# A decoder kernel's fp32 token products issued as four 32-column products, with shorter planned times

## The chip, the cores and the metric

The kernel runs on one core of one Trainium2 chip. The time is the device time of one execution in microseconds (us). A core has a matrix engine, TensorE (PE in the rows; PEld is its loading of the stationary operand), VectorE (DVE), ScalarE (ACT), GpSimd (POOL) and a queue engine, SyncE (SP), which issues most DMA transfers. Each engine works through its own program in order and waits on semaphores. Products are accumulated in PSUM, in eight banks.

## What is computed

A decoder of two layers on x of shape (2, 1024, 256) and a context of shape (2, 154, 192), each layer being self-attention, cross-attention and a mixture of eight experts (top 2) with 16 heads of 16:

```python
x = _layernorm(x + _L0_attn_ref(x, ...), axis=-1)      # ALiBi, half the heads forward, half backward
x = _layernorm(x + _L0_xattn_ref(x, ctx_768, ...), axis=-1)
x = _layernorm(x + _L0_ffn_ref(x, ...), axis=-1)
x = _layernorm(x + _L1_attn_ref(x, ...), axis=-1)
x = _layernorm(x + _L1_xattn_ref(x, ctx_768, ...), axis=-1)
x = _layernorm(x + _L1_ffn_ref(x, ...), axis=-1)       # latent attention, then experts
```

The products that the change touches are those with weights of 256 columns (query, key, value, latent and output projections), all in fp32: `x @ Wq`, `x @ Wk`, `x @ Wv`, `out @ Wf` and the like, over 2048 tokens.

## The kernel before

The program is a sequence of stages with a barrier between them (`stage_done`). Token stages t0 to t7 do everything that is per token; between them stand the attention stages (at0, xa0, at1, xa1, mla) and the expert stages. t7 has no TensorE work.

A token stage handles 16 tiles of 128 tokens as 8 pairs. For a pair p of a stage that follows attention ("proj"): `stage_rows` on ScalarE copies the attention output, `pe_tra` transposes it (L1094, 4 transposes), `act_att` copies that out of PSUM, `pe_prj` multiplies by the output weights (L1102, 4 products with 256 moving columns), VectorE adds the residual and takes moments, GpSimd makes the reciprocal deviation, VectorE normalises, `pe_trx` transposes again (L1112), `act_xts` copies that out. Then come the units of the next projection, `pe_unit`: kinds "qk" and "latent" (L1132, 2 products with 512 columns), "klat" (L1135, 1 product with 512), "vlat" (L1140, 2 with 256), "v" (L1146, 4 with 256), and "logits" (L1151, with 8 columns). A q or k unit is then split into three bf16 parts: `act_first`, `dve_unit`, `act_second`, `pool_third`, and `store_unit` on SP writes it to DRAM (L873). When the first units are stored, the SP step "ahead" loads them back for the attention stage that follows (L687 for cross-attention), and TensorE already does the first row maxima of that stage ("early": L1562 with L1565, or L1662; and "emove", L1574 or L1671) inside the token stage. Stage t0 also holds the context's keys (L1398) and values (L1409, and L1415 with 26 stationary columns).

In what order each engine does these steps is not written by hand. `make_plan` gives each step an engine, a duration in us, a lag and what it needs; `list_order` makes a list schedule of them, repeats it 150 times with shifted priorities, and keeps the order whose planned end is earliest. The durations decide the order only; all real waiting is by semaphores.

An fp32 product shows as two records on PE and two weight loads on PEld. A transpose shows as one. In the attention stages `pe_values` (L1823) already issues four products with 32 stationary columns each, one for each head of a group, whose results go to PSUM partitions 0 to 31, 32 to 63, 64 to 95 and 96 to 127.

Of the kernel before, what the change touches and what calls it, by code (L numbers as in the profile page):

```python
# [31 lines left out]
P = 128  # L32
# [449 lines left out]
def build_decoder(nc, a, out):  # L482
    stack = ExitStack()
    with stack:  # L484
# [113 lines left out]
        x_rows = dram("x_rows", (T, D))  # L598
        y_rows = dram("y_rows", (1 + 2 * T + NSLOT, D))

        stage_done = sem("stage_done")
        stages = []

# [117 lines left out]
        def token_stage(name, wn, source, norm, rms, outs, w, x_out=True, h_rows=None, final=False,  # L721
# [37 lines left out]
            def make_plan():  # L759
# [11 lines left out]
                for p in range(n_pairs if has_in else 0):  # L771
                    if source == "proj":
                        task("ACT", "rows", p, 0.6, 0.15, ("tra", p - 4))
                        task("PE", "tra", p, 0.55, 0.2, ("rows", p), ("att", p - 2))
                        task("ACT", "att", p, 0.6, 0.15, ("tra", p), ("prj", p - 4))
                        task("PE", "prj", p, 1.75, 0.2, ("att", p), ("add", p - 2))
                    else:
                        task("SP", "load", p, 1.0, 5.0 if p < 4 else 3.5, ("add", p - 4))
                    task("DVE", "add", p, 0.75 if source == "proj" else 1.9, 0.15, ("prj", p), ("load", p),
                         (normed if not norm else "norm", p - 4), ("more", p - 4))  # L780
                    task("DVE", "moments", p, 1.25, 0.15, ("add", p), ("square", p - 4))
                    if norm:
                        if source == "proj":
                            task("POOL", "spread", p, 1.05, 0.2, ("moments", p))
                        else:
                            task("ACT", "root", p, 0.35, 0.15, ("moments", p))
                            task("DVE", "shift", p, 0.45, 0.15, ("root", p), ("norm", p - 4))
                        task("DVE" if source == "proj" else "ACT", "norm", p, 0.85, 0.15, ("spread", p), ("shift", p))
                    if rms is not None:
                        if norm:  # L790
                            task("DVE", "again", p, 1.25, 0.15, ("norm", p), ("rms", p - 4))
                        task("POOL", "square", p, 2.0, 0.2, ("again" if norm else "moments", p))
                        task("DVE", "rms", p, 1.1, 0.15, ("square", p), ("trx", p - 4))
                    if x_out == "add":
                        task("POOL", "more", p, 1.25, 0.2, ("add", p))
                    if units:
                        task("PE", "trx", p, 0.55, 0.2, (normed, p), ("xts", p - 2))
                        task("ACT", "xts", p, 0.65, 0.15, ("trx", p), ("unit", half_end(p // 2 - 2) - 1))
                    if between_sp:
                        task("ACT", "keep", p, 0.6, 2.0, (normed, p))  # L800
                    if final:
                        task("SP", "final", p, 0.5, 2.0, ("norm", p))
                for u, (kind, o, f, part, half) in enumerate(units):
                    needs = [("xts", 2 * half + 1), ("xin", half), ("evict", u - n_work)]
                    if kind in ("klat", "vlat"):
                        needs.append(("latent", list(lats)[half]))
                    task("PE", "unit", u, {"klat": 0.9, "vlat": 0.9, "logits": 1.6}.get(kind, 1.75), 0.2, *needs)
                    if kind == "latent":
                        task("ACT", "latent", u, 0.65, 0.15, ("unit", u), ("unit", half_end(half - 2) - 1))
                        task("DVE", "evict", u, 0.1, 0.1, ("latent", u))  # L810
# [286 lines left out]
            def pe_prj(pe, p):  # L1097
                pe.wait_ge(t("att"), p + 1)
                wait(pe, t("r"), p - 1)
                for u in (2 * p, 2 * p + 1):  # L1100
                    for c in range(DC):
                        last = nc.tensor.matmul(bank[2 + p % 2][:, (u % 2) * D:(u % 2) * D + D], att[:, u % TPB, c, :],  # L1102
                                                wo[:, c, :], start=(c == 0), stop=(c == DC - 1))
                last.then_inc(t("prj_ps"), 1)

            def pe_trx(pe, p):
# [11 lines left out]
            def pe_unit(pe, u):  # L1118
# [10 lines left out]
                if kind in ("qk", "latent"):  # L1129
                    for c in range(DC):  # L1130
                        m = mat[:, c, :] if kind == "latent" else mat[:, c, f * P:f * P + P]
                        last = nc.tensor.matmul(ps[:, :], m, xt[:, c, :], start=(c == 0), stop=(c == DC - 1))  # L1132
                elif kind == "klat":
                    pe.wait_ge(t("lat"), half + 1)
                    last = nc.tensor.matmul(ps[:, :], mat[:, 0, f * P:f * P + P], lat[:, half % 2, :],  # L1135
                                            start=True, stop=True)
                elif kind == "vlat":
                    for n in range(2):
                        at0 = (part % 2) * 256 + n * P
                        last = nc.tensor.matmul(ps[:, n * D:n * D + D], lat[:, half % 2, at0:at0 + P], mat[:, 0, :],  # L1140
                                                start=True, stop=True)
                elif kind == "v":
                    for n in range(2):
                        at0 = (part % 2) * 256 + n * P
                        for c in range(DC):
                            last = nc.tensor.matmul(ps[:, n * D:n * D + D], xt[:, c, at0:at0 + P], mat[:, c, :],  # L1146
                                                    start=(c == 0), stop=(c == DC - 1))
                elif kind == "logits":
                    for n in range(4):
                        for c in range(DC):  # L1150
# [178 lines left out]
        class ContextPart:  # L1329
# [14 lines left out]
            def tasks(self, task):  # L1344
                task("DVE", "cclear", 0, 4.5, 0.15)
                for n in range(len(self.kunits)):
                    task("PE", "ckey", n, 1.1, 0.2, ("cload", 0), ("cbias", n - 2))
                    task("DVE", "cbias", n, 0.5, 0.15, ("ckey", n), ("cthird", n - 2))
                    task("ACT", "cfirst", n, 0.5, 0.15, ("cbias", n), ("cstore", n - 2))
                    task("DVE", "crest", n, 0.5, 0.15, ("cfirst", n))  # L1350
# [1 line left out]
                    task("POOL", "cthird", n, 0.8, 0.2, ("csecond", n))  # L1352
                    task("SP", "cstore", n, 1.8, 3.0, ("cthird", n))
                for n, (l, b, kb) in enumerate(self.vunits):
                    task("PE", "cvalue", n, 1.3 if kb else 0.9, 0.2, ("ckey", 0), ("cmove", n - 2))
                    task("DVE", "cmove", n, 0.6, 0.15, ("cvalue", n), ("cclear", 0), ("cbias", 0))

            def load(self, sp):
# [32 lines left out]
            def pe_keys(self, pe, n):  # L1391
# [3 lines left out]
                    pe.wait_ge(t("in"), 32)  # L1395
                wait(pe, t("u"), n - 1)
                for c in range(2):
                    last = nc.tensor.matmul(bank[n % 2][:, 0:self.n_tok],  # L1398
                                            w_ctx[l]["wk"][0:self.rows[c], c, f * P:f * P + P],
                                            ct[0:self.rows[c], c, :], start=(c == 0), stop=(c == 1))  # L1400
                last.then_inc(t("k_ps"), 1)

            def pe_values(self, pe, n):
# [2 lines left out]
                k0 = b * SC + kb * P  # L1406
                if kb == 0:
                    for c in range(2):
                        last = nc.tensor.matmul(bank[2 + n % 2][:, 0:D], ct[0:self.rows[c], c, k0:k0 + P],  # L1409
                                                w_ctx[l]["wv"][0:self.rows[c], c, :], start=(c == 0), stop=(c == 1))  # L1410
                else:
                    for h in range(HG):
                        for c in range(2):
# [1261 lines left out]
```

## Time and profile before

| | us |
|---|---|
| device time of three runs | 2170.81, 2182.7, 2184.18 (median 2182.7) |
| the profiled execution | 2172.1 |
| its span, first to last instruction | 2170.4 |
| PE busy | 1930.5 (89%), 10990 records |
| PEld busy | 1005.9 (46%) |
| DVE busy | 1280.8 (59%) |
| ACT busy | 1014.8 (47%) |
| POOL busy | 483.2 (22%) |
| TensorE clock granted, mean | 0.937 of full |

The busy shares are averages over stages with different limits. What a change in the token stages does has to be read in those stages: which engine waits there, and for whom. A timeline row gives its start in us from the span's start, then its length, which for a group of matmuls includes the tail of the last one; how fast matmuls follow each other is read from the starts of two rows that follow on each other without a wait.

### The profile page before, as it was taken

How to read it: one execution, taken by the hardware profiler on the slowest of the kernel's cores; microseconds unless marked ns; L12 is line 12 of the kernel's file. 1: busy time of each engine (PE TensorE's matmuls, PEld its weight loads, DVE VectorE, ACT ScalarE, POOL GpSimd, SP SyncE). 2: the span in 40 equal slices, each digit the busy share in tenths (PEclk: the TensorE clock that was granted, in tenths of full speed). 3: DMA queues.
4: the chain of work that ended last, by engine and by line, in shares of the span. 5: the costliest groups of instructions: out<-in, count | busy, mean ns of one | idle time of the engine just before them, and what ended most of it. 6: DMA issues, size and time to landing. Idle time of an engine off the chain costs nothing. (4 is left out here: it accounts for less than half of the span.)

```text
span 2170.4 us, 32928 instructions
## 1 busy us (share of the span) xinstructions
PE 1930.5 (89%) x10990; PEld 1005.9 (46%) x10991; DVE 1280.8 (59%) x2297; ACT 1014.8 (47%) x1953; POOL 483.2 (22%) x854
## 2 busy tenths in 40 slices
PE   7799999787699999968999999988887999977993
PEld 4344445333566666634222223253453444465662
DVE  4678874686612222257888888556586778553114
ACT  2266665576111111133666666754543666632333
POOL 2211104323132222112000000232352010033441
PEclk9899999898699999989999999998997999978997
DMA  7554304410811000035311112055045333051214
GB/s 185 131 114 64 61 5 89 105 31 31 330 48 32 31 29 31 29 115 128 60 31 30 30 31 30 1 130 107 10 97 105 49 48 60 2 194 44 65 63 134
DMA packets 98871, 157.90 MB, mean 73 GB/s; under 512 B 31415, under 2 KB 78839, under 8 KB 93559
## 3 DMA queue, kind: packets, MB, share of 16 engines
q1 hardware_dynamic: 86898, 131.55, 26.5%
q0 software_dynamic: 7488, 20.46, 3.0%
q10 hardware_dynamic: 4352, 4.20, 0.6%
q8 instruction: 74, 1.21, 0.3%
q14 instruction: 59, 0.48, 0.1%
HBM read 110.44 MB, written 44.72 MB: 71 GB/s over the span
## 5 line engine op out<-in xcount | busy, mean ns | idle before, releaser
L1859 ACT ACTIVATE arena<-psum 128x512 f32<-128x512 f32 (+1 forms) x1120 | 574.8, 593 | 334.0 <-PE psum L1805 227.8
L1604 DVE TENSOR_REDUCE arena<-psum 128x1 f32<-128x1024 f32 (+3 forms) x352 | 400.5, 1172 | 92.1 <-PE psum L1562 66.6
L1562 PE MATMUL psum<-arena 96*128 96x512 bf16 (+7 forms) x1280 | 356.9, 363 | 32.4 <-DVE arena L1590 12.4
L1805 PE MATMUL psum<-arena 99*128 99x512 bf16 (+7 forms) x1280 | 366.6, 354 | 10.2 <-ACT arena L1859 6.5
L1590 DVE CUSTOM_DVE_ANT_0 arena<-psum,arena 128x640 bf16<-128x640 f32 (+3 forms) x256 | 249.5, 1021 | 52.8 <-PE psum L1562 40.0
L1823 PE MATMUL psum<-arena 128*32 128x512 f32 (+3 forms) x2560 | 279.5, 538 | 0.9 <-ACT arena L1859 0.9
L2316 PE MATMUL psum<-arena 128*128 x780 | 269.6, 493 | 1.7 <-ACT arena L2370 1.1
L1562 PEld LDWEIGHTS psum<-arena 96*128 96x128 bf16 (+1 forms) x1280 | 101.3, 100 | 263.3 <-issue 99.2
L1805 PEld LDWEIGHTS psum<-arena 99*128 99x128 bf16 (+1 forms) x1280 | 124.8, 99 | 180.2 <-ACT arena L1859 83.1
L2420 DVE COPY arena<-psum 128x640 f32<-128x640 f32 (+1 forms) x78 | 59.3, 760 | 252.2 <-PE psum L2326 252.2
L2335 PE MATMUL psum<-arena 128*128 (+1 forms) x780 | 189.1, 384 | 2.1 <-DVE arena L2423 1.2
L2316 PEld LDWEIGHTS psum<-arena 128*128 128x128 f32 x780 | 143.5, 192 | 81.6 <-issue 24.0
L1620 POOL CAST arena<-arena 32x128 bf16<-32x128 f32 x48 | 13.5, 282 | 742.8 <-DVE arena L1611 742.8
L2335 PEld LDWEIGHTS psum<-arena 128*128 128x128 f32 (+1 forms) x780 | 138.7, 189 | 30.5 <-issue 16.0
L1132 PE MATMUL psum<-arena 128*128 128x512 f32 x240 | 123.4, 654 | 16.4 <-DMA arena<-in_xT 9.4
L2229 POOL DMA_INDIRECT arena<-x_rows,arena x78 | 75.8, 972 | 233.1 <-PE psum L2304 197.6
L1678 DVE TENSOR_REDUCE arena<-psum 128x4 f32<-128x616 f32 x128 | 99.9, 796 | 46.8 <-PE psum L1662 46.4
L2413 DVE TENSOR_TENSOR arena<-arena,psum 128x704 f32<-128x704 f32 x39 | 34.7, 891 | 155.3 <-PE psum L2316 155.3
L2265 POOL DMA_INDIRECT y_rows<-arena x78 | 77.0, 987 | 158.9 <-ACT arena L2387 158.6
L1823 PEld LDWEIGHTS psum<-arena 128*32 128x32 f32 x2560 | 61.2, 109 | 107.0 <-issue 67.4
L2014 ACT ACTIVATE arena<-psum 128x512 f32<-128x512 f32 x160 | 92.5, 602 | 31.0 <-PE psum L1952 29.4
L1808 PE MATMUL psum<-arena 128*128 128x128 bf16 x512 | 98.5, 221 | 0.0
(207 smaller groups left out, 2353.2 us busy)
## 6 DMA issues: line engine op xcount, KB each, us to landing
arena<-k_parts SPq DMA_DIRECT2D x144, 128.0 KB
q_halves<-arena SPq DMA_DIRECT2D x80, 192.0 KB, 2.9
arena<-q_halves SPq DMA_DIRECT2D x40, 384.0 KB, 4.9
arena<-in_L_ffn_up SPq DMA_DIRECT2D x8, 1408.0 KB, 17.8
arena<-q_halves SPq DMA_DIRECT2D x40, 256.0 KB, 5.4
k_parts<-arena SPq DMA_DIRECT2D x48, 192.0 KB, 3.1
arena<-in_L_ffn_down SPq DMA_DIRECT2D x9, 1024.0 KB, 13.9
arena<-y_rows SPq DMA_DIRECT2D x32, 256.0 KB, 4.1
```

Source lines behind the costliest of these rows:

```text
L1132: last = nc.tensor.matmul(ps[:, :], m, xt[:, c, :], start=(c == 0), stop=(c == DC - 1))
L1562: last = nc.tensor.matmul(dst[:, base + lo:base + hi], q[0:rows, qh, h, qb % 4 * P:qb % 4 * P + P], k[0:rows, h, key0 + lo:key0 + hi], sta ...
L1590: last = nc.vector.tensor_tensor_reduce(out=self.unread[:, turn % 2, n_h * width:n_h * width + width], in0=src[:, n_h * pitch:n_h * pitch ...
L1604: nc.vector.tensor_reduce(dst, src, AX.X, ALU.max).then_inc(t("taken"), 1)
L1678: nc.vector.tensor_reduce(dst, src, AX.X, ALU.max).then_inc(t("taken"), 1)
L1805: last = nc.tensor.matmul(b[:, at0:at0 + width], kk[0:rows, h, kb * P:kb * P + P], q[0:rows, qh, h, c0:c1], start=True, stop=diag is None)
L1808: last = nc.tensor.matmul(b[:, at0 + diag - c0:at0 + diag - c0 + P], identb, mask_right if at.modes[g] == "bwd" else mask_left, start=Fals ...
L1823: last = nc.tensor.matmul(bank[o_bank][32 * h:32 * h + 32, c0:c1], v_st[g % 2][:, kb, h, :], probs[k % at.ahead][:, h, c0:c1], start=first ...
L1859: nc.scalar.activation(probs[k % at.ahead][:, heads[0]:heads[-1] + 1, c0:c1], bank[st_bank[no % 3]][:, 0:len(heads) * width].rearrange("p ...
L2014: nc.scalar.activation(place(j, tile), src, ACT.Exp, scale=QSCALE).then_inc(t("p"), 1)
L2316: last = nc.tensor.matmul(bank[2 * w + hf][:, 0:half], xT[:, s, c, :], wu[:, ds(e, 1), c, w, hf * half:hf * half + half].rearrange("p o f ...
L2335: last = nc.tensor.matmul(bank[7][:, 0:D], hT[0:fw[f], s, f, :], w2[f][0:fw[f], ds(e, 1), :].rearrange("p o d -> p (o d)"), start=(f == 0) ...
```

## The change

A helper `by_columns` issues one product as four, one for each 32 of the 128 stationary columns, each to its own 32 PSUM partitions, with the same moving operand. It is used in `pe_prj`, in the units "qk", "latent", "klat", "vlat" and "v", and for the context's keys and its first 128 values' rows. Transposes, logits and the early maxima stay as they were. The planned durations of those steps go down by about two fifths to a half, and the orders of all engines in the token stages are made anew from them.

```diff
+        def by_columns(out, lhsT, rhs, start, stop):
+
+            for r in range(0, P, 32):
+                last = nc.tensor.matmul(out[r:r + 32], lhsT[:, r:r + 32], rhs, start=start, stop=stop)
+            return last
...
-                        task("PE", "prj", p, 1.75, 0.2, ("att", p), ("add", p - 2))
+                        task("PE", "prj", p, 1.0, 0.2, ("att", p), ("add", p - 2))
...
-                    task("PE", "unit", u, {"klat": 0.9, "vlat": 0.9, "logits": 1.6}.get(kind, 1.75), 0.2, *needs)
+                    task("PE", "unit", u, {"klat": 0.5, "vlat": 0.5, "logits": 1.6}.get(kind, 1.0), 0.2, *needs)
...
-                        last = nc.tensor.matmul(bank[2 + p % 2][:, (u % 2) * D:(u % 2) * D + D], att[:, u % TPB, c, :],
-                                                wo[:, c, :], start=(c == 0), stop=(c == DC - 1))
+                        last = by_columns(bank[2 + p % 2][:, (u % 2) * D:(u % 2) * D + D], att[:, u % TPB, c, :],
+                                          wo[:, c, :], start=(c == 0), stop=(c == DC - 1))
...
-                        last = nc.tensor.matmul(ps[:, :], m, xt[:, c, :], start=(c == 0), stop=(c == DC - 1))
+                        last = by_columns(ps[:, :], m, xt[:, c, :], start=(c == 0), stop=(c == DC - 1))
...
-                    task("PE", "ckey", n, 1.1, 0.2, ("cload", 0), ("cbias", n - 2))
+                    task("PE", "ckey", n, 0.7, 0.2, ("cload", 0), ("cbias", n - 2))
...
-                    task("PE", "cvalue", n, 1.3 if kb else 0.9, 0.2, ("ckey", 0), ("cmove", n - 2))
+                    task("PE", "cvalue", n, 1.3 if kb else 0.55, 0.2, ("ckey", 0), ("cmove", n - 2))
```

TensorE's program in stage t1 before, from the sixth projection to the first maxima. The L1132 x2 in the second row is the second unit, L1102 x4 one pair's projection, L1112 and L1094 x4 one pair's transposes, L1662 x8 two of the early maxima of the cross-attention.

```order
L1102 MATMUL psum<-arena 128x256 x4
L1132 MATMUL psum<-arena 128x512 x2
L1112 MATMUL psum<-arena 128x128 x4
L1132 MATMUL psum<-arena 128x512 x4
L1112 MATMUL psum<-arena 128x128 x4
L1094 MATMUL psum<-arena 128x128 x4
L1102 MATMUL psum<-arena 128x256 x8
L1132 MATMUL psum<-arena 128x512 x4
L1112 MATMUL psum<-arena 128x128 x4
L1662 MATMUL psum<-arena 128x154 x8
```

The same place after, from the first unit on. All products by columns stand on the helper's line L604: 32x512 x8 is one unit (the second unit is the first of the three in x24), 32x256 x16 one pair's projection; L1118 is the transpose before the units, L1667 the maxima.

```order
L604 MATMUL psum<-arena 32x512 x8
L604 MATMUL psum<-arena 32x256 x16
L1118 MATMUL psum<-arena 128x128 x8
L604 MATMUL psum<-arena 32x256 x16
L604 MATMUL psum<-arena 32x512 x24
L1118 MATMUL psum<-arena 128x128 x8
L604 MATMUL psum<-arena 32x512 x16
L1118 MATMUL psum<-arena 128x128 x8
L1667 MATMUL psum<-arena 128x154 x8
```

What moved: the second unit stood behind 6 of the 8 projections, with 4 units, 2 projections and the transposes of four pairs between itself and the first L1662; now it stands behind all 8 projections, with 4 units and the transposes of four pairs between itself and L1667.

SP's queue in the same stage, before and then after: x2 is one unit's store, the rows of L687 (L693 after) are the step "ahead", which loads what TensorE's first maxima read.

```order
L873 DMA q_halves<-arena 64x3x512 x6
L687 DMA arena<-q_halves 48x2x2048
L687 DMA arena<-q_halves 32x2x2048
L687 DMA arena<-q_halves 16x2x2048
L873 DMA q_halves<-arena 64x3x512 x2
```

```order
L879 DMA q_halves<-arena 64x3x512 x4
L693 DMA arena<-q_halves 48x2x2048
L693 DMA arena<-q_halves 32x2x2048
L693 DMA arena<-q_halves 16x2x2048
L879 DMA q_halves<-arena 64x3x512 x6
```

What moved: the load stood behind three stores and now stands behind two, those of the two units that it reads.

## Rows read from the trace of the kernel before

**Rows 1.** Windows of t0 to t6: length, busy PE PEld DVE ACT POOL (records), clock.

```profile
5.00:82.00 77.00, 68.57 (x263) 37.17 (x263) 39.43 (x85) 25.05 (x41) 21.48 (x24) 0.98 0.68 160
342.00:396.00 54.00, 43.09 (x189) 30.16 (x189) 29.11 (x73) 22.39 (x40) 18.11 (x30) 0.88 0.57 131
537.00:575.00 38.00, 33.71 (x192) 30.96 (x192) 20.58 (x67) 13.02 (x24) 7.41 (x16) 0.82 0.98 382
950.00:1032.00 82.00, 64.36 (x200) 32.75 (x201) 60.87 (x125) 34.32 (x65) 19.45 (x20) 0.87 0.52 133
1418.00:1466.00 48.00, 38.62 (x189) 26.50 (x189) 29.16 (x72) 22.43 (x40) 17.53 (x29) 0.99 0.64 150
1564.00:1648.00 84.00, 68.83 (x267) 40.82 (x265) 58.45 (x145) 34.61 (x61) 38.65 (x72) 0.93 0.41 101
1905.00:1944.00 39.00, 34.81 (x196) 31.34 (x194) 24.04 (x66) 13.36 (x24) 20.27 (x40) 0.82 0.70 270
```

**Rows 2.** Timeline of PE in t1: start, length, group, what it waited for.

```profile
344.44 1.09 PE L1094 MATMUL psum<-arena 128*128 128x128 f32 x8 [1.62 <-ACT arena L1001]
...
359.09 1.88 PE L1132 MATMUL psum<-arena 128*128 128x512 f32 x4
360.81 0.60 PE L1112 MATMUL psum<-arena 128*128 128x128 f32 x4
...
365.56 0.60 PE L1112 MATMUL psum<-arena 128*128 128x128 f32 x4
...
380.68 1.18 PE L1662 MATMUL psum<-arena 96*128 96x154 bf16 x8 [2.88 <-DMA arena<-q_halves]
...
387.07 1.88 PE L1132 MATMUL psum<-arena 128*128 128x512 f32 x4
```

**Rows 3.** Groups of PE by line and shape: busy, mean ns; idle and releaser.

```profile
L1132 PE MATMUL psum<-arena 128*128 128x512 f32 x240 | 123.4, 654 | 16.4 <-DMA arena<-in_xT 9.4 <-ACT arena L1029 2.9 <-DVE arena L1275 2.8
L1102 PE MATMUL psum<-arena 128*128 128x256 f32 x320 | 78.7, 395 | 2.5 <-ACT arena L1009 2.5
```

**Rows 4.** Timeline of PE in t0, behind context products of 64 rows.

```profile
22.05 1.99 PE L1132 MATMUL psum<-arena 128*128 128x512 f32 x4
23.87 1.89 PE L1146 MATMUL psum<-arena 128*128 128x256 f32 x8
25.61 1.39 PE L1398 MATMUL psum<-arena 128*128 128x308 f32 x4
```

**Rows 5.** Timeline of PE in at0, around two steps of four 32-column products.

```profile
301.63 0.38 PE L1805 MATMUL psum<-arena 105*128 105x512 bf16 x1
301.94 1.92 PE L1823 MATMUL psum<-arena 128*32 128x512 f32 x16
303.80 0.83 PE L1562 MATMUL psum<-arena 102*128 102x512 bf16 x4
```

**Rows 6.** Timeline of PEld for the same two steps.

```profile
302.40 0.13 PEld L1823 LDWEIGHTS psum<-arena 128*32 128x32 f32 x4 [0.30 <-ACT arena L1859]
302.83 0.13 PEld L1823 LDWEIGHTS psum<-arena 128*32 128x32 f32 x4 [0.30 <-issue]
```

**Rows 7.** Timeline of POOL in t1: the second unit's third part.

```profile
368.06 1.09 POOL L948 TENSOR_TENSOR arena<-arena 128x512 bf16<-128x512 f32 x1 [0.91 <-ACT arena L1049]
```

**Rows 8.** Timeline of SP in t1: the step "ahead".

```profile
373.55 1.42 SPq L687 DMA_DIRECT2D arena<-q_halves x3
```

**Rows 9.** Timeline of PE in t4.

```profile
1441.69 1.04 PE L1094 MATMUL psum<-arena 128*128 128x128 f32 x8
...
1456.16 0.69 PE L1662 MATMUL psum<-arena 96*128 96x154 bf16 x8 [1.35 <-DMA arena<-q_halves]
```

**Rows 10.** Timeline of PE in at0: a fast group of 32-column products.

```profile
317.22 0.86 PE L1823 MATMUL psum<-arena 128*32 128x256 f32 x16
318.01 0.39 PE L1805 MATMUL psum<-arena 105*128 105x512 bf16 x1
```

**Rows 11.** Window of at0, columns as in rows 1.

```profile
335.70:341.00 5.30, 5.26 (x69) 3.09 (x64) 1.38 (x3) 3.95 (x9) 0.76 (x2) 1.00 0.00 0
```

More of the change, by code:

```diff
@@ L1131, in pe_unit @@
                         m = mat[:, c, :] if kind == "latent" else mat[:, c, f * P:f * P + P]
-                        last = nc.tensor.matmul(ps[:, :], m, xt[:, c, :], start=(c == 0), stop=(c == DC - 1))
+                        last = by_columns(ps[:, :], m, xt[:, c, :], start=(c == 0), stop=(c == DC - 1))
                 elif kind == "klat":
                     pe.wait_ge(t("lat"), half + 1)
-                    last = nc.tensor.matmul(ps[:, :], mat[:, 0, f * P:f * P + P], lat[:, half % 2, :],
-                                            start=True, stop=True)
+                    last = by_columns(ps[:, :], mat[:, 0, f * P:f * P + P], lat[:, half % 2, :], start=True, stop=True)
                 elif kind == "vlat":
@@ L1139, in pe_unit @@
                         at0 = (part % 2) * 256 + n * P
-                        last = nc.tensor.matmul(ps[:, n * D:n * D + D], lat[:, half % 2, at0:at0 + P], mat[:, 0, :],
-                                                start=True, stop=True)
+                        last = by_columns(ps[:, n * D:n * D + D], lat[:, half % 2, at0:at0 + P], mat[:, 0, :],
+                                          start=True, stop=True)
                 elif kind == "v":
@@ L1145, in pe_unit @@
                         for c in range(DC):
-                            last = nc.tensor.matmul(ps[:, n * D:n * D + D], xt[:, c, at0:at0 + P], mat[:, c, :],
-                                                    start=(c == 0), stop=(c == DC - 1))
+                            last = by_columns(ps[:, n * D:n * D + D], xt[:, c, at0:at0 + P], mat[:, c, :],
+                                              start=(c == 0), stop=(c == DC - 1))
                 elif kind == "logits":
@@ L1397, in pe_keys @@
                 for c in range(2):
-                    last = nc.tensor.matmul(bank[n % 2][:, 0:self.n_tok],
-                                            w_ctx[l]["wk"][0:self.rows[c], c, f * P:f * P + P],
-                                            ct[0:self.rows[c], c, :], start=(c == 0), stop=(c == 1))
+                    last = by_columns(bank[n % 2][:, 0:self.n_tok],
+                                      w_ctx[l]["wk"][0:self.rows[c], c, f * P:f * P + P],
+                                      ct[0:self.rows[c], c, :], start=(c == 0), stop=(c == 1))
                 last.then_inc(t("k_ps"), 1)
@@ L1408, in pe_values @@
                     for c in range(2):
-                        last = nc.tensor.matmul(bank[2 + n % 2][:, 0:D], ct[0:self.rows[c], c, k0:k0 + P],
-                                                w_ctx[l]["wv"][0:self.rows[c], c, :], start=(c == 0), stop=(c == 1))
+                        last = by_columns(bank[2 + n % 2][:, 0:D], ct[0:self.rows[c], c, k0:k0 + P],
+                                          w_ctx[l]["wv"][0:self.rows[c], c, :], start=(c == 0), stop=(c == 1))
                 else:
```

## Prediction

> **What bounds the kernel now.** I began with the page's busy shares and its 40 slices, which say that TensorE is near 90% busy on the whole, then cut out the seven token stages with the window view, since nothing else changes [rows 1]. The reader should see in each window how much of it PE fills: 43.1 of 54.0 us in t1, 33.7 of 38 in t2, 38.6 of 48 in t4, 34.8 of 39 in t6, and less in t0 (68.6 of 77), t3 (64.4 of 82) and t5 (68.8 of 84), whose windows also hold the first loads and, in t3 and t5, a DVE that is 60.9 and 58.5 us busy. Then the timeline of PE in t1 [rows 2]: from 344.44 on group follows group; the one wait of over half a us is 2.88 us at 380.68, for the q halves that the step "ahead" loads back. So in t1, t2, t4 and t6 TensorE sets the end, and what the change does to its own pace goes straight into the time. In t3 and t5 part of it falls into waits.
>
> **What the array does for a product by columns.** Before: from 359.09 to 360.81 one unit, 2 products of 128x512 in 4 records, takes 1.72 us, 0.43 a record [rows 2]; with 256 columns 8 records take 1.74 us, 0.22 each [rows 4]. After, the same work is 4 x 2 products with 32 stationary columns. The trace has this form already, in at0: 8 products of 128x512 with 32 columns, 16 records, start at 301.94 and the next line starts at 303.80 [rows 5]. The weight loads show the beat inside: the loads come in fours, 302.40 and then 302.83 [rows 6]. So four records run side by side, and four take 0.43 us. But a 32-column product also has two records, so four products, which are one whole product now, take 2 x 0.43 = 0.86 us, exactly what the one 128-column product takes. The four strips were already all at work in the 128-column product; splitting a full product into strips makes nothing free. I take the array time of every changed product as unchanged. The planned 1.0 us for a projection or a unit is then wrong and 1.75 was right (1.72 and 1.74 measured).
>
> **What each switch costs.** From bf16 products with 128 columns to 32-column ones, 301.63 to 301.94 is 0.31 us, where 512 bf16 columns need half of an fp32 record's 0.43, so 0.10 is added; the first four take 0.46 (301.94 to 302.40) and not 0.43; at the end, from the last four's start (302.83 + 0.43 = 303.26) to 303.80 is 0.54, 0.11 more [rows 5, 6]. What runs in fp32 with 128 columns behind such a drain starts 0.10 us slow for 512 columns (22.05 to 23.87 is 1.82 against 1.72) [rows 2, 4]; for transposes, whose loads are shorter, I take 0.03. One run of products by columns between other work thus costs 0.10 + 0.03 + 0.11 + about 0.02 = 0.25 us. The built order has 59 such runs: t0 4, t1 9, t2 6, t3 12, t4 8, t5 14, t6 6. In t0 something comes back: its context products switch array shapes already, and each of about 16 restarts costs 0.03 instead of 0.10, so -1.1 against +0.8: -0.3 us. t2 and t6, 6 runs each: +1.5 each, +3.0. t3: the first 3 runs stand where PE waits for the pairs' rows, 9 count, +2.2. t5: 6 of 14 fall into waits for DVE, 8 count, +2.0.
>
> **What the new order costs in t1 and t4.** There the load "ahead" decides. In t1 the second unit ends at 365.56, its third part on POOL at 369.15 (368.06 + 1.09) [rows 7], the load is issued at 373.55 [rows 8], and the maxima start at 380.68 [rows 2]: 15.1 us from the unit's end. In the new order that unit has two more projections (2 x 1.74) and one more pair's transposes (0.44) ahead of it, and some five and a half runs (1.4): it ends near 365.56 + 5.3 = 370.9. The load no longer stands behind a third store; the landing of its own two stores still comes first, so this wins little; I take 0.3. The maxima then start near 385.7, 5.0 later. TensorE has only some 9 us of work meanwhile and waits about 5.7 us instead of 2.88. Behind it one pair's transposes less are left (in this clock 0.9), so t1 ends +4.1. The last units' store, and the barrier behind it, follow as before. In t4 the second unit ends at 1441.69 and the maxima start at 1456.16, 14.5 us [rows 9]; in its new order one projection, two pairs' transposes and 1.4 of switches more are ahead of it, +4.0 to +4.1. The wait there was 1.35 us, and the eight records behind it took 0.69 [rows 9]; in t1, behind 2.88 us, they took 1.18 [rows 2], as the granted clock was lower: 0.88 for that window against 0.99 in t4 [rows 1]. With a wait of about 4 us I add 0.7 for this: +4.8.
>
> **Sum.** 4.1 + 4.8 + 3.0 + 2.2 + 2.0 - 0.3 = +15.8 us, on the profiled execution's 2172.1: 2187.9. That execution lies 10.6 below the median of three, 2182.7; the four times known form two pairs, near 2171 and near 2183. I put the forecast in the middle, 2187.9 + 6 = 2194. Nearly nothing hides the drains in t1, t2, t4, t6; were all of them hidden everywhere, 8.9 us remain, from the loads.
>
> **Rivals.**
>
> *A, the products do halve, as the new durations say.* The 240 records of L1132 and 320 of L1102 have 123.4 and 78.7 us busy [rows 3], 202 together; half is 101, on top of the drains: 2194 - 101, about 2093. For it: only that four records run side by side. Against it: rows 5 and 6. The Trainium skill ("TensorEngine Tiling (Array Packing)", Tiling Modes and Performance Considerations) promises up to 4x for column tiling when the stationary side has 32 columns or fewer, and a drain at a change of mode; by its speedup the time would be far lower, but here the stationary side has 128. Chance 0.03.
>
> *B, the new order is a better one (not slower).* One mechanism: more independent work stands between dependent steps, so waits of TensorE in t3 and t5 close. Idle there is 17.6 and 15.2 us of the windows [rows 1]. If a third closes, -11, and if the earlier load in t1 and t4 wins 3 us each, the sum is about -1: near 2177. It decides for "not slower" from 16 us of closed waits, for faster by over 1% from 38, more than those two stages have. For it: shorter durations in the plan put more steps in between. Against it: the plan is now wrong where the old one was right. Chance 0.10.
>
> *C, TensorE's queue can't deliver the records.* A product is now four times as many instructions. With 512 columns a matmul and its load come every 0.107 us, with 256 every 0.054, for 1984 pairs (248 products x 8). Bounds: 16 records in 0.79 us, 0.049 each [rows 10], so no cost, against 69 records in 5.30, 0.077 each [rows 11], so 1984 x 0.023 = +46, of which perhaps four fifths count: 2194 + 37 = 2231. I take nothing, as the short row is nearest in form, but it may have been fed from a full queue, and a stage's run is longer. The Trainium skill ("TensorE: Matmul & The Clock Gate", Part 1) states about 62 ns per matmul where the sequencer's program decodes them, which would be an estimated +16 us here. Chance 0.14.
>
> *D, long stretches of column products are granted the half clock.* At 1.2 GHz each would take twice as long, well over +50 us. In at0, where such records run among others, the window stood at clock 1.00 [rows 11]. Chance 0.03.
>
> **How the numbers follow.** Forecast 0.70, A 0.03, B 0.10, C 0.14, D 0.03. The forecast's own range is +5 to +30 on its base, 2177 to 2212. For 8 in 10 I take 2177 to 2224: left out are A, D, the lower half of B and the upper part of C. One per cent, 22 us, is about what can be told from no change here. Slower by over 1% than 2182.7 (over 2204.5): a quarter of the forecast's chance, most of C, and D, together 0.33. Faster by over 1%: A and a part of B, 0.06. Within: 0.61.
>
> **What would show it.** Line L604 in groups of four records 0.43 us apart (0.22 for 256 columns), a unit still 1.7 us from start to next start; 0.1 us more at each change of form; the wait for the q halves at L1667 near 6 us in t1 and 4 in t4; PE's clock a little lower behind it. Groups of 256 columns more than 0.24 us apart would mean C; a unit near 0.9 us, A; waits of PE in t3 and t5 much shorter, B. The forecast is wrong if the second unit's data come back earlier than 15 us behind its end, or if DVE and ACT, whose orders were made anew too, hold TensorE up elsewhere.

## The result and the profile after

The changed kernel took 2201.5 us, median of four runs (2195.5 to 2210.3), against 2177.4 for the kernel before on the same chip (four runs, 2170.8 to 2184.2). The ratio is 1.0114, 95% interval 1.0057 to 1.0170: slower, by 24 us. The profiled execution has a span of 2193.8 us against 2170.4, 23.4 more. The rows of the page of after on engines and on the new line:

```profile
span 2193.8 us, 37536 instructions
PE 1935.8 (88%) x13294; PEld 946.6 (43%) x13295; DVE 1282.3 (58%) x2297; ACT 1015.5 (46%) x1953; POOL 482.8 (22%) x854
L604 PE MATMUL psum<-arena 128*32 128x256 f32 (+1 forms) x3072 | 255.3, 478 | 25.3 <-DMA arena<-in_xT 9.5
```

PE is busy 5 us longer, of 23. The rest is time in which it waits. Nothing has halved: the products that now stand on L604 were busy 261 us before (L1132, L1102, L1135, L1140, L1146, L1398 and L1409 together), and are busy 255 us now. The windows of t0 to t6, as [rows 1]:

```profile
3.00:79.00 76.00, 65.74 (x742) 25.99 (x743) 38.82 (x85) 24.53 (x41) 22.66 (x31) 0.99 0.71 171
340.00:398.00 58.00, 44.88 (x473) 21.77 (x473) 28.98 (x70) 22.68 (x40) 18.01 (x30) 0.86 0.53 123
539.00:577.00 38.00, 33.84 (x384) 23.61 (x384) 19.47 (x63) 13.33 (x24) 7.59 (x16) 0.90 0.98 381
953.00:1035.00 82.00, 64.53 (x577) 22.47 (x577) 59.49 (x122) 34.27 (x64) 18.55 (x20) 0.86 0.50 123
1425.00:1482.00 57.00, 41.84 (x474) 21.43 (x475) 29.36 (x71) 22.79 (x40) 17.46 (x29) 0.93 0.57 137
1577.00:1664.00 87.00, 69.30 (x744) 29.35 (x744) 58.76 (x145) 33.87 (x60) 38.00 (x69) 0.95 0.40 94
1924.00:1967.00 43.00, 37.41 (x386) 26.87 (x384) 23.07 (x64) 13.24 (x24) 20.25 (x40) 0.82 0.64 245
```

In t1 PE is busy 1.8 us longer than before in a window longer by 4 us, in t4 3.2 us longer in one longer by 9. For a fair comparison I cut the trace of each kernel at the last record of one attention or expert stage and the first score or expert record of the next. Between these marks, in us (t2 and t6 with the routing behind them); the last row is all attention and expert stages together and the end:

| | before | predicted | after | e1 columns, old order | e2 whole, new order | e12 whole, new durations, other draw |
|---|---|---|---|---|---|---|
| t0 | 81.6 | -0.3 | -2.8 | 0.0 | -3.5 | -1.9 |
| t1 | 55.3 | +4.1 | +5.9 | -1.4 | +2.6 | +1.9 |
| t2 | 63.5 | +1.5 | +0.8 | +0.9 | -1.8 | -0.7 |
| t3 | 91.3 | +2.2 | +4.2 | +2.2 | +4.2 | +0.8 |
| t4 | 51.5 | +4.8 | +7.6 | +2.4 | +8.8 | +3.2 |
| t5 | 80.7 | +2.0 | +6.4 | +0.8 | +3.4 | +5.0 |
| t6 | 62.2 | +1.5 | +4.8 | +0.6 | +6.0 | +3.5 |
| others | 1684.4 | 0 | -3.5 | +1.3 | +5.9 | +8.4 |

These columns come from one profiled execution each and show where time goes better than how much. Three things bear on them (the experiments named here are told below). e2's profiled execution is slower than its median (2197.7 against 2192.8 us, mean clock 0.933 against before's 0.937), so its column adds up to 25.5 us where its runs measure 17. The stage xa0, which no edit touches, takes 138 us in before, after, e1, e3, e8 and s3, but 141 to 145 in the other eight traces, e11 with after's order and s2 with right durations among them. And the same order differs from trace to trace: t3 is +4.2 in after, +1.5 in e3 and +5.5 in e11, which have after's order there; t1, t5 and t6 are +4.9, +6.3, +5.7 in e3 and +4.4, +6.9, +4.4 in e11.

PE in t1 after; the first rows answer to [rows 2]. The row of SP behind them is the issue of the load "ahead":

```profile
340.58 1.94 PE L1100 MATMUL psum<-arena 128*128 128x128 f32 x8 [1.62 <-ACT arena L1007]
342.45 4.35 PE L604 MATMUL psum<-arena 128*32 128x256 f32 x64
...
353.02 1.94 PE L604 MATMUL psum<-arena 128*32 128x256 f32 x32 [0.25 <-ACT arena L1015]
354.89 0.66 PE L1100 MATMUL psum<-arena 128*128 128x128 f32 x4
355.38 0.60 PE L1118 MATMUL psum<-arena 128*128 128x128 f32 x4
...
371.75 0.66 PE L1118 MATMUL psum<-arena 128*128 128x128 f32 x4 [0.71 <-DVE arena L1234]
374.43 0.99 PE L1118 MATMUL psum<-arena 128*128 128x128 f32 x4 [2.02 <-DVE arena L1234]
376.10 6.26 PE L604 MATMUL psum<-arena 128*32 128x512 f32 x32 [0.69 <-ACT arena L1035]
382.29 1.10 PE L1118 MATMUL psum<-arena 128*128 128x128 f32 x8
383.23 0.70 PE L1667 MATMUL psum<-arena 96*128 96x154 bf16 x8
...
389.03 0.29 PE L1676 MATMUL psum<-arena 128*32 128x128 f32 x1
396.92 1.21 PE L1667 MATMUL psum<-arena 96*128 96x154 bf16 x8 [7.61 <-SPq L2585]
```

```profile
375.06 1.29 SPq L693 DMA_DIRECT2D arena<-q_halves  x3
```

And before, the first unit behind the wait of 2.88 us:

```profile
383.54 3.59 PE L1132 MATMUL psum<-arena 128*128 128x512 f32 x4
386.96 0.27 PE L1671 MATMUL psum<-arena 128*32 128x128 f32 x1
```

A pair's projection takes 353.02 to 354.89, 1.87 us, where 1.74 was its array time before; the transposes behind it 0.49, not 0.44. The maxima at 383.23 wait for nothing, where I forecast a wait near 6 us. The time is gone ahead of them, in 3.4 us of waits at 371.75, 374.43 and 376.10. Behind these waits two units take 6.2 us and not 3.4, the granted clock being 0.50 from 376 to 379. That is no new loss, though: before, the clock stood at half from 380.0, near the end of the wait of 2.88 us, to 386.8, and a unit took 3.42 us (383.54 to 386.96) in place of 1.72; after, it stood there from 374.6 to 381.4, as long. What t1 loses adds up from the rows: waits between its first transposes and the end of its last unit 4.9 us against 3.2 (with those under half a us and one of 0.75 at 384.68, not shown), nine runs of products by columns at 0.27 us, 2.4 (the 0.27 is measured in e1 below), and 1.7 in the last wait (7.61 against 5.89); 5.8 of 5.9 us.

### The profile page after: what moved, and what is told of

It reads as the page before. It is cut to its first block and busy times, and to the rows that moved or that the text cites. A ratio compares the mean times of both kernels' runs of the same rounds, so it can differ in the third digit from the quotient of the medians.

```text
span 2193.8 us, 37536 instructions
## 1 busy us (share of the span) xinstructions
PE 1935.8 (88%) x13294; PEld 946.6 (43%) x13295; DVE 1282.3 (58%) x2297; ACT 1015.5 (46%) x1953; POOL 482.8 (22%) x854
## 5 line engine op out<-in xcount | busy, mean ns | idle before, releaser
L1567 PE MATMUL psum<-arena 96*128 96x512 bf16 (+7 forms) x1280 | 356.6, 362 | 40.5 <-DVE arena L1595 12.0
L604 PE MATMUL psum<-arena 128*32 128x256 f32 (+1 forms) x3072 | 255.3, 478 | 25.3 <-DMA arena<-in_xT 9.5
L1567 PEld LDWEIGHTS psum<-arena 96*128 96x128 bf16 (+1 forms) x1280 | 100.4, 100 | 277.5 <-issue 102.4
L604 PEld LDWEIGHTS psum<-arena 128*32 128x32 f32 x3072 | 94.5, 114 | 154.9 <-issue 89.9
L1828 PEld LDWEIGHTS psum<-arena 128*32 128x32 f32 x2560 | 61.1, 109 | 107.1 <-issue 68.2
```

What stands on the lines that cost most here:

```text
L604: last = nc.tensor.matmul(out[r:r + 32], lhsT[:, r:r + 32], rhs, start=start, stop=stop)
L1567: last = nc.tensor.matmul(dst[:, base + lo:base + hi], q[0:rows, qh, h, qb % 4 * P:qb % 4 * P + P], k[0:rows, h, key0 + lo:key0 + hi], sta ...
L1828: last = nc.tensor.matmul(bank[o_bank][32 * h:32 * h + 32, c0:c1], v_st[g % 2][:, kb, h, :], probs[k % at.ahead][:, h, c0:c1], start=first ...
```

## The experiments

None of them leaves work out. "Before" is the kernel before, run beside each.

**e1, products by columns in the old order.** After's kernel, with the planned durations of before:

```diff
-                        task("PE", "prj", p, 1.0, 0.2, ("att", p), ("add", p - 2))
+                        task("PE", "prj", p, 1.75, 0.2, ("att", p), ("add", p - 2))
...
-                    task("PE", "unit", u, {"klat": 0.5, "vlat": 0.5, "logits": 1.6}.get(kind, 1.0), 0.2, *needs)
+                    task("PE", "unit", u, {"klat": 0.9, "vlat": 0.9, "logits": 1.6}.get(kind, 1.75), 0.2, *needs)
...
```

The two durations of the context's products in t0 go back with them.

> The products by columns, with the planned durations of the kernel before, so that every engine's order is that of before. Theory (array time unchanged; a switch of form costs about 0.25 us a run; the new order costs on top): the stages t1 to t6 grow by their runs alone, 0.25 us each, so the kernel is 8 to 15 us slower than before and 8 to 16 us faster than the changed kernel. If the switches cost nothing where they stand: within 3 us of before. If the order costs nothing and the products by columns cost everything: as slow as the changed kernel, +24 us. If the new durations were right: slower than the changed kernel.

Measured: ratio 1.0015 [0.9999, 1.0030], +3 us, under the 8 to 15 that I expected. PE in t1:

```profile
346.20 0.66 PE L1100 MATMUL psum<-arena 128*128 128x128 f32 x4
346.79 1.94 PE L604 MATMUL psum<-arena 128*32 128x256 f32 x32
348.65 0.66 PE L1100 MATMUL psum<-arena 128*128 128x128 f32 x4
...
378.90 0.73 PE L1667 MATMUL psum<-arena 96*128 96x154 bf16 x8 [2.66 <-DMA arena<-q_halves]
```

From 346.20 to 348.65 a projection and a transpose take 2.45, against 2.18 before (1.74 + 0.44): 0.27 for one run by columns, so the price per run was right. It has 64 runs, four of them parted only by the context's 26-column products (in the changed kernel 63, or the 59 of the prediction without these), some 16 us of PE's time, and 3 show. Part goes into waits: in t4 the one for the q halves shrank from 1.35 [rows 9] to 0.62. Part is the clock: its mean over twelve executions is 0.941, against 0.938 for before over seventeen. At half clock that is 2 x 0.0024 x 2175, some 10 us less, which gives back about 5 us. The two profiled executions agree: in e1's trace the clock stood at half for 259 us, in before's for 271, in t1 for 9 against 15 us, enough to make t1 come out shorter there. Whether products by columns raise the clock or these executions happened to have more of it is open.

**e2, whole products in the new order.** Before's products, after's durations (the same lines the other way round, the context's two among them):

> Whole products of 128 columns as before, with the planned durations of the changed kernel, so the order is that of the changed kernel and no switch of form is added. Theory: what is left is the order: t1 and t4 keep the waits of the transposes before the units for the normalisation, and the kernel is 10 to 16 us slower than before; added to the run above it makes up the 24 us. If the whole loss comes from the columns: within 3 us of before.

Measured: 1.0080 [1.0058, 1.0102], +17 us, just above the 10 to 16 that I expected. Without one product by columns, the order alone loses most of the 24. With e1's 3 that makes 20 of 24, within the noise of the three. In t4:

```profile
1462.15 3.70 PE L1132 MATMUL psum<-arena 128*128 128x512 f32 x8 [0.88 <-ACT arena L1029]
1469.56 1.97 PE L1112 MATMUL psum<-arena 128*128 128x128 f32 x8 [3.71 <-DVE arena L1229]
```

after has the same wait at the same place, L1234 being the same normalisation:

```profile
1458.68 3.64 PE L604 MATMUL psum<-arena 128*32 128x512 f32 x32 [0.76 <-ACT arena L1035]
1466.06 1.65 PE L1118 MATMUL psum<-arena 128*128 128x128 f32 x8 [3.74 <-DVE arena L1234]
1467.50 1.23 PE L1667 MATMUL psum<-arena 96*128 96x154 bf16 x8
1468.66 4.42 PE L604 MATMUL psum<-arena 128*32 128x512 f32 x32
```

Here one sees who is late. DVE in t4 of after:

```profile
1460.28 0.41 DVE L1221 BATCH_NORM_AGGREGATE arena<-arena 128x2 f32<-128x6 f32 x2
1461.45 0.75 DVE L1265 SCALAR_TENSOR_TENSOR arena<-psum,arena 128x512 f32<-128x512 f32 x1 [0.76 <-ACT arena L1046]
1463.17 0.75 DVE L1265 SCALAR_TENSOR_TENSOR arena<-psum,arena 128x512 f32<-128x512 f32 x1 [0.96 <-ACT arena L1046]
1464.07 2.58 DVE L1234 TENSOR_SCALAR arena<-arena 128x256 f32<-128x256 f32 x4 [0.15 <-DVE arena L1265]
```

And GpSimd, which makes the reciprocal deviations between the moments and the normalisation:

```profile
1461.62 0.71 POOL L962 TENSOR_TENSOR arena<-arena 128x2 f32<-128x2 f32 x1
1462.61 0.71 POOL L962 TENSOR_TENSOR arena<-arena 128x2 f32<-128x2 f32 x1
```

The last two pairs' moments are ready at 1460.69, their deviations at 1462.33 and 1463.32. The normalisation stands in DVE's queue behind two units' second steps (L1265), each of which waits for ScalarE, and begins at 1464.07, 1.7 us after the first of them could have. The plan reckons with 1.0 us for a unit that takes 1.72; that it put the units first for this reason is argued from the durations, not shown.

**e3, two strips.** After with two products of 64 columns in place of four:

```diff
-            for r in range(0, P, 32):
-                last = nc.tensor.matmul(out[r:r + 32], lhsT[:, r:r + 32], rhs, start=start, stop=stop)
+            for r in range(0, P, 64):
+                last = nc.tensor.matmul(out[r:r + 64], lhsT[:, r:r + 64], rhs, start=start, stop=stop)
```

> The changed kernel with two products of 64 columns in place of four of 32: the same order, the same number of switches, half as many instructions. Theory (the cost lies in switches and order, not in the number of instructions): the same as the changed kernel within 3 us, records in twos 0.43 us apart for 512 columns. If the number of instructions costs time: 5 us or more faster than the changed kernel.

Measured: 2200.8 us, 1.0130 [1.0108, 1.0153], the same as after. Its line on the page, to be put beside after's above:

```profile
L604 PE MATMUL psum<-arena 128*64 128x256 f32 (+2 forms) x1536 | 255.2, 479 | 24.6 <-DMA arena<-in_xT 9.1
```

Half the instructions, 255.2 us busy against 255.3: the number of instructions costs nothing, and rival C falls. In after, 64 records at 348.08 in t1 take 3.60 us to the next line, 0.056 each, run after run. The Trainium skill ("TensorE: Matmul & The Clock Gate", Part 1) has about 62 ns per matmul as the bound where the sequencer's program decodes them; these records come closer together than that and stay at the array's own beat.

**e4, the transposes by columns too.** The idea: if everything is in one form, the switches go, and with them their 0.25 us. The transposes of t1 to t6 as four products with the identity each:

```diff
-                        last = nc.tensor.transpose(bank[p % 2][:, at0:at0 + P], ats[:, u % TPB, c * P:c * P + P], ident)
+                        last = by_columns(bank[p % 2][:, at0:at0 + P], ats[:, u % TPB, c * P:c * P + P], ident, True, True)
...
-                        last = nc.tensor.transpose(bank[4 + p % 2][:, at0:at0 + P], tr_row(u)[:, c * P:c * P + P], ident)
+                        last = by_columns(bank[4 + p % 2][:, at0:at0 + P], tr_row(u)[:, c * P:c * P + P], ident, True, True)
```

> The changed kernel with the transposes of the token stages also issued as four 32-column products with the identity, so that between projection, transposes and units TensorE keeps one form; order unchanged. Four fp32 products with 128 moving columns need 2 x 4 records that run in fours of 0.053 us, 0.107 us in all, as long as one transpose takes now (0.109). Theory: of the 59 runs some 45 lose their switches, 0.25 us each, and the kernel is 6 to 11 us faster than the changed one. If a switch costs nothing: no change. If eight records in 0.107 us are more than the queue can deliver: slower than the changed kernel by 2 us or more, with the transposes over 0.13 us each.

Measured: 2221.8 us, 1.0214 [1.0195, 1.0233]; not 6 to 11 us faster than after but 20 slower. The expectation took 0.053 us for four records with 128 moving columns; by its own measure, 0.43 us for four with 512, they take 0.107. The group of those records:

```profile
L604 PE MATMUL psum<-arena 128*32 128x128 f32 x2816 | 101.3, 293 | 38.0 <-ACT arena L1026 18.8 <-ACT arena L1007 8.1 <-DVE arena L1234 6.0
```

352 transposes became 2816 records, 8 for each: four strips times the two records of an fp32 product, where a transpose has one. Eight of them make 2 x 0.107, so each transpose should take 0.21 us and not 0.11: 352 x 0.109 is 38 us more, against 29 that the two profiles differ by. The other 9 would be the switches, but that is the rest of a subtraction, not a measurement. A product by the identity is no free replacement for a transpose in fp32.

**e7, more switches.** e1, with only every second product of a projection by columns, so that a projection has two runs and not one:

```diff
+                        product = by_columns if c else nc.tensor.matmul
-                        last = by_columns(bank[2 + p % 2][:, (u % 2) * D:(u % 2) * D + D], att[:, u % TPB, c, :],
-                                          wo[:, c, :], start=(c == 0), stop=(c == DC - 1))
+                        last = product(bank[2 + p % 2][:, (u % 2) * D:(u % 2) * D + D], att[:, u % TPB, c, :],
+                                       wo[:, c, :], start=(c == 0), stop=(c == DC - 1))
```

> The order and the planned durations of before; units by columns; in each projection the first and third product whole, the second and fourth by columns, so a projection holds two runs by columns instead of part of one. Theory (a switch costs TensorE 0.25 us a run, and the stages pay where TensorE is the limit): some 45 runs more than with all products by columns and the old order, 6 to 12 us slower than that kernel (1.0015 of before), so 9 to 15 us slower than before. If switches are free, because TensorE has slack wherever they stand: within 2 us of that kernel.

Measured: 1.0128 [1.0106, 1.0150], +28 us, 25 above e1. PE in t1:

```profile
349.14 0.60 PE L1109 MATMUL psum<-arena 128*128 128x256 f32 x2
349.67 0.64 PE L604 MATMUL psum<-arena 128*32 128x256 f32 x8
350.23 0.70 PE L1109 MATMUL psum<-arena 128*128 128x256 f32 x2
350.86 0.64 PE L604 MATMUL psum<-arena 128*32 128x256 f32 x8
351.43 0.66 PE L1100 MATMUL psum<-arena 128*128 128x128 f32 x4
351.93 0.60 PE L1109 MATMUL psum<-arena 128*128 128x256 f32 x2
```

A projection and the transposes behind it take 2.79 us (349.14 to 351.93), against 2.45 with one run in e1 and 2.18 with none before. So the second run costs 0.34, not 0.25: where a whole product follows (350.23 to 350.86 is 0.63, its array time 0.44) the restart is dear, 0.10 of it as in [rows 4]. The trace has 116 runs against e1's 64; 52 x 0.34 is 18 of the 25 us. The rest is about what the clock makes: its mean over e7's six executions is 0.938 against e1's 0.941, by the working above some 6 us. (xa0 alone, which the edit doesn't touch, takes 144.7 us in this trace against 138.4 in e1's.) Switches do reach the time, then, once there are enough of them between such products. The expectation, 6 to 12 us more than e1, was too low; why these 52 runs show whole and e1's 64 do not is open beyond that.

**e8 and e9, one duration at a time; e10, durations too long.** Whole products, and of the new durations only the projection's (e8), or only the units' (e9); then 2.5 and 1.3 us in place of 1.75 and 0.9 (e10):

```diff
-                        task("PE", "prj", p, 1.75, 0.2, ("att", p), ("add", p - 2))
+                        task("PE", "prj", p, 2.5, 0.2, ("att", p), ("add", p - 2))
...
-                    task("PE", "unit", u, {"klat": 0.9, "vlat": 0.9, "logits": 1.6}.get(kind, 1.75), 0.2, *needs)
+                    task("PE", "unit", u, {"klat": 1.3, "vlat": 1.3, "logits": 1.6}.get(kind, 2.5), 0.2, *needs)
...
```

> Whole products; only the projection's planned duration is 1.0, the units' stay 1.75. Theory (the loss of the new order, 17 us, comes from steps that wait in VectorE's queue behind units that take longer than planned): less than half of the 17 us, 0 to 8 us. If it comes from the second unit standing behind more projections: 8 us or more.

> Whole products; only the units' planned durations are short (1.0, 0.5), the projection's stays 1.75. Theory as above: more than half of the 17 us, 9 us or more. If the projections are the cause: under 8 us.

> Whole products, planned durations about 1.4 times what they take (2.5 for projection and unit, 1.3 for klat, vlat). Theory (what costs is that TensorE looks cheap, so that the plan sees another engine as the limit): little, 0 to 6 us slower. If any wrong duration costs as much as a short one: 12 us or more slower.

Measured: e8 1.0042 [1.0026, 1.0057], +9 us; e9 1.0015 [0.9997, 1.0033], +3; e10 1.0067 [1.0044, 1.0089], +15. All three missed: I held the units for the main part, the projection for less than half, and durations that are too long for nearly harmless. The units alone cost next to nothing, the projection alone half, both together 17, so the parts don't add up. (e2 also shortens the context's two durations, but these act in t0 alone, where e2 is 3.5 us faster than before.) A plan wrong on the long side loses almost as much.

**s2, s3 and e12, other draws.** The list schedule shifts its priorities at random, so one order is one draw. s2 and s3 are before with two other seeds, e12 is e2 with another seed:

```diff
-    draw = np.random.RandomState(1)
+    draw = np.random.RandomState(2)
```

> The kernel before, all planned durations as before, only the random numbers of the list scheduler drawn from seed 2. Theory (the new order loses because its durations are wrong): within 5 us of before. If any new draw of the order costs about as much: 10 us or more slower.

> The same with seed 3: within 5 us of before by the theory; 10 us or more slower if the old order was a lucky draw.

> Whole products as before, all four durations of the change, and another seed for the shifts of priority among which the list schedule looks (2 in place of 1). The first draw of this order cost 17 to 18 us. If the wrong durations themselves lose the time, a second draw from them loses again, 8 to 20 us (the known kernels with one or more wrong durations lie 3, 9, 15 and 17 above before, so the size may vary). If the first draw was an unlucky one and durations matter little, this one lies within 5 us of before, as two other draws with the old durations did.

Measured: s2 1.0006 [0.9986, 1.0026], s3 1.0001 [0.9985, 1.0017], e12 1.0096 [1.0062, 1.0131], +19 us. Three draws with the right durations agree within 2 us, two draws with all of them too short lose 17 and 19. So the loss of the new order isn't one unlucky draw; it comes with the durations. How much it is depends on which are wrong (3 to 19 us in e2, e8, e9, e10 and e12).

PE's idle time in front of the second transposes (L1112, L1118 after) ranks the kernels much as their times do. The group in before, s3, e10, e12, e2 and after, in this order:

```profile
L1112 PE MATMUL psum<-arena 128*128 128x128 f32 x192 | 31.8, 304 | 18.7 <-ACT arena L1020 17.6 <-DVE arena L1238 1.0
```

```profile
L1112 PE MATMUL psum<-arena 128*128 128x128 f32 x192 | 31.1, 299 | 19.0 <-ACT arena L1020 18.1 <-DVE arena L1238 0.5 <-ACT arena L1029 0.3
```

```profile
L1112 PE MATMUL psum<-arena 128*128 128x128 f32 x192 | 32.4, 306 | 25.8 <-ACT arena L1020 18.8 <-DVE arena L1229 4.7 <-DVE arena L1238 1.8
```

```profile
L1112 PE MATMUL psum<-arena 128*128 128x128 f32 x192 | 32.7, 306 | 25.7 <-ACT arena L1020 19.9 <-DVE arena L1238 3.1 <-DVE arena L1229 2.6
```

```profile
L1112 PE MATMUL psum<-arena 128*128 128x128 f32 x192 | 33.5, 316 | 27.7 <-ACT arena L1020 18.6 <-DVE arena L1229 6.7 <-DVE arena L1238 2.3
```

```profile
L1118 PE MATMUL psum<-arena 128*128 128x128 f32 x192 | 33.5, 314 | 27.6 <-ACT arena L1026 19.3 <-DVE arena L1234 6.5 <-DVE arena L1243 1.8
```

The wait for ScalarE is in all of them; that for DVE's normalisation (L1229, L1234) is not among the three that the rows of the fast ones name, and is 2.6 to 6.7 us in the slow ones. e8 and e9, 9 and 3 us slower than before, lie between, with 21.8 and 21.9 us of idle time. In after the group has 9 of the 23 us. That these waits go with the loss does not yet show that they make it; e11 asks that.

**e11, that wait taken away in t4.** After, with the normalisation of the last two pairs set ahead of the two units' second steps in DVE's order:

```diff
+            if name == "t4":
+                dve = plan["DVE"]
+                for pair in (6, 7):
+                    dve.remove(("norm", pair))
+                at = next(n for n in range(dve.index(("moments", 7)), len(dve)) if dve[n][0] == "evict")
+                dve[at:at] = [("norm", 6), ("norm", 7)]
```

> The changed kernel, except that in stage t4 VectorE normalises pairs 6 and 7 ahead of the evictions of units 4 and 5 and not behind them. Theory (TensorE's 3.74 us wait there, for L1234, is the normalisation queued behind evictions that wait for units slower than planned): the wait shrinks to about 1.2 us, stage t4 gets 2 to 4 us shorter. If the wait is the chain projection, moments, deviation itself: no change in t4.

Measured: 1.0088 [1.0063, 1.0114], against after's 1.0114 not told apart. PE in t4:

```profile
1468.48 0.66 PE L1124 MATMUL psum<-arena 128*128 128x128 f32 x4 [0.84 <-DVE arena L1240]
1469.49 0.66 PE L1124 MATMUL psum<-arena 128*128 128x128 f32 x4 [0.35 <-DVE arena L1240]
1470.54 0.69 PE L1673 MATMUL psum<-arena 96*128 96x154 bf16 x8 [0.39 <-DMA arena<-q_halves]
1472.79 5.27 PE L604 MATMUL psum<-arena 128*32 128x512 f32 x32 [1.56 <-ACT arena L1041]
```

The wait of 3.74 became 1.19, as expected, but the stage is only 0.3 us shorter (58.7 against 59.0; 60.3 in e3, which has after's order), where I had expected 2 to 4. Behind it new waits appear, 0.39 for the q halves and 1.56 for ScalarE's copy of the transposes, and the two units behind take 5.2 us, not 4.4. So the normalisation was late by the order, but the load of the q halves and ScalarE were hardly earlier: the wait moved on. Mending this one place by hand did not mend the order. So the loss is shown for the order as a whole, by e2 and e12, and not wait by wait.

## Why the prediction was right or wrong

- **"I take the array time of every changed product as unchanged": right.** The new line is busy 255 us where half would be some 130, and 64 records of 256 columns take 3.60 us, 0.225 for four. Rival A is refuted by the rows and by e3.
- **"One run of products by columns between other work thus costs 0.25 us": right beside transposes** (0.27 in e1), too low between whole products of the same kind (0.34 in e7). As a sum it was too high: with the old order all 64 runs together show as 3 us, as some vanish in waits and e1 has less half clock. The sentence "Nearly nothing hides the drains in t1, t2, t4, t6" failed: these four stages have 31 of e1's runs, some 8 us, and are 2.5 us longer together.
- **t1 and t4, "there the load 'ahead' decides": the size nearly right, the place wrong.** The load came when forecast: the second unit was done near 367.2, which is the forecast 370.9 in a stage that began 3.9 us earlier, and the load was issued at 375.06, 7.9 us behind it, as 8.0 before. But PE did not arrive to wait for it. Two waits for DVE and one for ScalarE stood ahead of it, and the half-clock stretch that had stood behind the load's wait now stood behind these. I did not look for them, as I had followed only PE's, POOL's and SP's orders and not DVE's, though the prediction named that as a way to be wrong. Forecast +4.1 and +4.8, measured +5.9 and +7.6. In t1, 1.7 of this is the tail, which the forecast took "as before": "emove" (L1676) now stands behind both last units and not ahead of the last, the next stage's first row comes 7.9 us behind it in both traces, and its wait is 7.61 and not 5.89. In t4 the wait for DVE's normalisation, 3.74 us, stands in place of the 4 us for the load, and the two units behind take 4.4 us.
- **"t5 ... 8 count, +2.0" and "t2 and t6 ... +1.5 each" (t6), t3 "+2.2": mis-sized.** Measured +6.4, +4.8 and +4.2; e3 and e11, with after's order in these stages, have 6.3 and 6.9, 5.7 and 4.4, but 1.5 and 5.5 in t3, so that t5 and t6 are missed, and t3 is within the scatter. I priced only switches in these stages and left the order at nothing. e1, which has the switches without the order, shows 0.8, 0.6 and 2.2 there; e2, which has the order without the switches, 3.4, 6.0 and 4.2. In t5 the waits in front of the next stage's score products (L1562, L1567 after) are 10.2 us after against 6.1, which has 4 of the 6.4.
- **t0 "-0.3"**: measured -2.8, and -3.5 with whole products, so a gain of the order and not of the switches.
- **Rival B** (the new order is a better one): refuted by e2 and e12. C: refuted by e3. D: long stretches of column products had the full clock (0.99 over the window of t0, where they fill most of PE's time; 3.60 us for 64 records at 348.08 in t1).

The sum was +15.8 on the profiled execution and came out at +23.4; the forecast of 2194 lay 7.5 below the median of 2201.5, inside its range of 2177 to 2212. So the direction and the range were right and the split was not: the forecast gave the order 8.9 us, in t1 and t4 alone, and the switches the rest, where the order has 17 to 19 of the 24, in five of the seven stages. That the total is near is in part luck, an order priced too low and switches priced too high. I had weighted "within 1%" at 0.61, reckoned from 2182.7, and 2201.5 lies 0.9% above that; against the four runs beside it the ratio is 1.0114, with an interval that holds 1.01, so it lies on the edge. None of the thirteen kernels is faster than before.

## What to carry to other kernels

Before products are split into strips of the array, count the columns times the records: a product that already fills the 128 columns gains nothing, and each change of form costs. Where an order is made from planned durations, measure first and write the measured time into the plan; all of them 40% too short cost 17 to 19 us here, more than the edit that they were made for, and 40% too long 15 us. Compare more than one trace of a stage before a difference of 2 or 3 us in it is explained. To price a new order, read each engine's order in it, not only that of the engine that sets the end.

## What was not expected of the hardware

- Into and out of the 32-column form costs about 0.10 us each way, to which comes a slow restart: 0.27 us a run beside transposes (e1), 0.34 between whole products (e7). The Trainium skill ("TensorEngine Tiling (Array Packing)", Key Properties) says that a change of tiling mode drains TensorE; the traces agree, and put these numbers to it. That 64 such runs may still show as only 3 us (e1) was not expected.
- Waits of 2 or 3 us were followed by the lower granted clock, so that they cost more than themselves: behind waits of 0.71 and 2.02 us in t1 it was 0.50 from 374.6 us on, and two units took 6.2 us in place of 3.4; before, with the wait of 2.88 us, it was 0.50 from 380.0 on, and one unit took 3.4 in place of 1.72.
- The clock also differs from execution to execution in code that no edit touches. xa0 took 5.1 and 6.7 us longer in e2 and e12 than in before, with PE busy 117.0 and 119.3 us in a window of 142, against 112.9 of 137, and a mean clock of 0.89 and 0.87 against 0.90; in after it was 0.92. What sets it was not tried.
